# Local attention and FFN stack on one Trainium2 core: exponentials in two halves, v copied last, splits ahead of the sums, another order of banks

## The diff under test

On ScalarE the eight exponentials of a unit are issued in two halves of four, with the copy of the FFN's transposed input (k=1) or of the next tile (k=2) between them instead of ahead of them. The copy of v (`v_out`) goes to the end of the slot, behind `z_out` and, in k=3, behind the third Gelu and the table load for Exp; in k=0 it stays. On VectorE `hidden_rest` and `place_rest` (hn_lo and h_lo) go ahead of `sum_squares`. The widening's first product goes to the two ps_qk banks and its second to ps_t and ps_w, and the waits on the banks are exchanged to match.

```diff
@@ project_qk
                         if tile(i - 3):
-                            pe.wait_ge(S["u_done"], HC * (N + i - 3) + 2)
+                            pe.wait_ge(S["u_done"], HC * (N + i - 3) + 1)
@@ turn_banks_free
                     if k == 0 and tile(i - 3):
-                        pe.wait_ge(S["u_done"], HC * (N + i - 3) + 1)
+                        pe.wait_ge(S["u_done"], HC * (N + i - 3) + 2)
@@ widen
-                    if j == 1 and unit(s):
+                    if j == 0 and unit(s):
                         pe.wait_ge(S["squared"], U + s + 1)
                         pe.wait_ge(S["rot_sin"], U + s + 1)
@@ wide_banks
-            return ((ps_t, ps_w), (ps_qk[:, 0:BANK], ps_qk[:, BANK:2 * BANK]),
+            return ((ps_qk[:, 0:BANK], ps_qk[:, BANK:2 * BANK]), (ps_t, ps_w),
                     (ps_s[:, 0:BANK], ps_s[:, BANK:2 * BANK]))[j]
@@ act_stack
-                def exponentials(v):
-                    act.wait_ge(S["max_ready"], U + v + 1)
-                    wait(act, S["inverted"], U + v - 1)
-                    for h in range(HEADS):
+                def exponentials(v, half):
+                    if half == 0:
+                        act.wait_ge(S["max_ready"], U + v + 1)
+                        wait(act, S["inverted"], U + v - 1)
+                    for h in range(GROUP * half, GROUP * half + GROUP):
                         e = sc.activation(probs[:, h, :], ps_s[:, P * h:P * h + P], ACT.Exp,
                                           bias=nmax[:, v % 2, h:h + 1], accum_out=rsum[:, v % 2, h:h + 1])
-                    e.then_inc(S["exp_done"], 1)
+                    if half:
+                        e.then_inc(S["exp_done"], 1)
...
                 if unit(s - 3):
                     p_out(s - 3)
+                if unit(s - 2):
+                    exponentials(s - 2, 0)
                 if k == 1 and tile(i - 2):
                     hidden_out(i - 2)
                 if k == 2 and tile(i + 1):
                     place_tile(i + 1)
                 if unit(s - 2):
-                    exponentials(s - 2)
-                if unit(s):
+                    exponentials(s - 2, 1)
+                if unit(s) and k == 0:
                     v_out()
...
                 if wide:
                     gelu(i - 2, 2)
                     sc.activation(warm[:, 1:2], eps_t[:, 0:1], ACT.Exp)
+                if unit(s) and k:
+                    v_out()
@@ dve_stack
                 if unit(s - 3):
                     norm_z(s - 3)
+                if k == 1 and tile(i - 2):
+                    hidden_rest(i - 2)
+                if k == 2 and tile(i + 1):
+                    place_rest(i + 1)
                 if unit(s):
                     sum_squares()
...
-                if k == 1 and tile(i - 2):
-                    hidden_rest(i - 2)
                 if k == 1 and i + 2 < T:
                     enter_stats(dve, p, i + 2)
-                if k == 2 and tile(i + 1):
-                    place_rest(i + 1)
```

## The computation

```python
def _layer(x, ...):                       # twice in a stack
    h = shift_token(x)
    q, k, v = split(h @ wqkv)             # 8 heads of 64
    q = l2norm(q) * qs;  k = l2norm(k) * ksc
    q, k = rotary_xpos(q, k)
    x = x + local_attention(q, k, v) @ wo # softmax over 128 keys per window
    h = layernorm(shift_token(x)) * lg + lb
    a, g = split(h @ w1 + b1)
    return x + (a * gelu(g)) @ w2 + b2

x = x + 0.5 * stack(_layernorm(x))
x = x + causal_attention(_layernorm(x))
x = x + 0.5 * stack(_layernorm(x))
```

## Where the time went without the edit

| what | before |
|---|---|
| median of the runs | 2938.36 us |
| profiled execution, its own time | 2940.89 us |
| its span in the profile | 2939.0 us |
| PE busy | 2567.4 us (87%) |
| VectorE (DVE) busy | 1919.5 us (65%) |
| ScalarE (ACT) busy | 1701.0 us (58%) |
| GpSimd (POOL) busy | 1176.2 us (40%) |
| stretch 2400 to 2600 us, second stack: PE, DVE, ACT, POOL busy | 177.34, 136.42, 135.14, 139.16 us |
| granted TensorE clock in that stretch | 0.98 |

### One profiled run, no edit

The page is one execution under the profiler, slowest core; times in us unless marked ns, Lnnn a source line. Parts: engine busy times, 40 slices in busy tenths (PEclk is TensorE's granted clock), DMA queues, the critical chain, the costliest instruction groups (busy, mean ns, idle before and its releaser), DMA issues.

```text
span 2939.0 us, 70309 instructions
## 1 busy us (share of the span) xinstructions
PE 2567.4 (87%) x27016; PEld 2046.1 (70%) x27016; DVE 1919.5 (65%) x3364; ACT 1701.0 (58%) x4821; POOL 1176.2 (40%) x732
## 2 busy tenths in 40 slices
PE   4888988888859998999989998999878898888985
PEld 3676767677647776777767776777657677777774
DVE  5777666666456665666656665666667776666663
ACT  3666666666635554555545554555456766676663
POOL 5878767676430000000010000000088876767671
PEclk7999999999979999999999999999979999999998
DMA  4111111111010000000000000000001111111111
GB/s 116 31 33 29 27 32 28 31 27 30 20 41 9 7 4 9 9 8 7 1 13 8 7 4 13 9 7 4 1 21 31 32 28 30 27 30 29 31 29 35
DMA packets 81798, 65.28 MB, mean 22 GB/s; under 512 B 38983, under 2 KB 64371, under 8 KB 81523
## 3 DMA queue, kind: packets, MB, share of 16 engines
q1 hardware_dynamic: 81523, 61.57, 8.6%
HBM read 10.17 MB, written 2.10 MB: 4 GB/s over the span
## 4 chain that ended last, share of the span: by engine, by line
PE 69%; ACT 12%; issue 8%; DVE 7%; DMA 1%; SPq 1%; POOL 0%; DVEq 0%; POOLq 0%; ACTq 0%
PE ps_z L895 8%; PE ps_qk L862 7%; ACT probs L487 6%; PE ps_z L339 5%; PE ps_z L289 4%; PE ps_v L881 4%; PE ps_s L316 4%; PE ps_qk L245 4%; PE ps_t L356 3%; PE ps_v L245 3%; PE ps_w L920 3%; PE ps_t L326 3%; PE ps_w L911 2%; PE ps_w L925 2%; DVE ca_nmax L1216 2%
## 5 line engine op out<-in xcount | busy, mean ns | idle before, releaser
L770 POOL TENSOR_TENSOR rn<-ss,minus_half 128x16 f32<-128x16 f32 x128 | 373.7, 2919 | 149.8 <-DVE ss L659 148.5
L487 ACT ACTIVATE probs<-ps_s,nmax 128x128 f32<-128x128 f32 x1024 | 359.9, 382 | 47.6 <-DVE nmax L670 46.8
L1055 ACT COPY ca_pt<-ps_t 128x128 f32<-128x128 f32 (+3 forms) x384 | 163.2, 425 | 332.1 <-PE ps_t L881 332.1
L764 POOL TENSOR_TENSOR t<-t 128x1024 f32<-128x1024 f32 x128 | 303.6, 2372 | 107.6 <-DVE t L647 107.5
L895 PE MATMUL ps_z<-ca_pt,va 128*64 128x128 f32 x4608 | 307.2, 278 | 0.9 <-DVE ca_z L1194 0.9
L862 PE MATMUL ps_qk<-qm 64*128 64x512 f32 (+2 forms) x1152 | 278.5, 367 | 5.8 <-ACT ca_p L1079 5.8
L862 PE MATMUL ps_s<-qm 64*128 64x512 f32 (+2 forms) x1152 | 278.3, 367 | 0.0
L895 PEld LDWEIGHTS ps_z<-ca_pt,va 128*64 128x64 f32 x4608 | 246.4, 137 | 43.9 <-issue 37.5
L1305 POOL TENSOR_SCALAR xn<-x,ca_mv,ca_rstd 128x128 f32<-128x128 f32 x32 | 24.9, 793 | 620.4 <-PE ps_qk L936 620.3
L602 POOL TENSOR_TENSOR ln_ve<-ln_mv,eps_t 128x4 f32<-128x4 f32 x16 | 3.2, 201 | 638.8 <-DVE ln_mv L595 638.7
L1079 ACT ACTIVATE ca_p<-ps_qk,ca_nmax 128x128 f32<-128x128 f32 (+7 forms) x256 | 189.9, 742 | 117.5 <-DVE ca_nmax L1216 114.9
(11 more groups left out here) (194 smaller groups left out, 6957.5 us busy)
## 6 DMA issues: line engine op xcount, KB each, us to landing
v_mix<-v_cur SPq DMA_DIRECT2D x248, 128.0 KB, 2.3
m_cur<-m_sb SPq DMA_DIRECT2D x32, 256.0 KB, 2.5
h<-y SPq DMA_DIRECT2D x32, 128.0 KB
h<-y SPq DMA_DIRECT2D x32, 127.0 KB
result<-x SPq DMA_DIRECT2D x4, 512.0 KB, 4.2
x<-in_x_in SPq DMA_DIRECT2D x4, 448.0 KB, 7.2
cos_t<-in_rot_cos SPq DMA_DIRECT2D x2, 512.0 KB, 5.7
sin_t<-in_rot_sin SPq DMA_DIRECT2D x2, 512.0 KB, 6.1
```

What stands on the lines that cost most here:

```text
L487: e = sc.activation(probs[:, h, :], ps_s[:, P * h:P * h + P], ACT.Exp, bias=nmax[:, v % 2, h:h + 1], accum_out=rsum[:, v % 2, h:h + 1])
L764: g.tensor_tensor(t1[:, s % 2, :, :, :], t1[:, s % 2, :, :, :], t2[:, :, :, :], ALU.add)\
L770: g.tensor_tensor(rn[:, :], ss[:, :], minus_half[:, :], ALU.pow).then_inc(S["powered"], 1)
```

## Measured

New time over old: 0.9707, so faster.

| what | before | after |
|---|---|---|
| median of the runs | 2938.80 us (4 runs) | 2853.55 us (4 runs, 2852.37 to 2855.52) |
| span of the profiled execution | 2939.0 us | 2851.2 us |
| PE busy | 2567.4 us (87%) | 2523.7 us (89%) |
| PE idle (span less busy) | 371.6 us | 327.5 us |
| DVE / ACT / POOL busy | 1919.5 / 1701.0 / 1176.2 us | 1915.1 / 1707.9 / 1174.6 us |

The ratio is 0.9707, with a 95% interval of 0.9695 to 0.9719: 85 us faster (88 us between the spans of the two profiled executions). The causal attention between the stacks kept its length: its first and last reads of xn are 847.2 and 1810.4 us before, 803.9 and 1766.6 us after, 963 us apart in both. So each stack gave some 43 us. PE ran the same 27016 matmuls in both, yet was busy 44 us less: a matmul takes longer at the lower clock, and the clock rose. So its busy time, too, holds some of what was won.

The account below looks back on a forecast made before the run. TensorE, nearly full in the stacks, waits for ScalarE where it stands still. About 102 us at most, less 25 and 13 given back, leaves about 64; with 12 for the clock, 76 us: 2862 us, range 2825 to 2905.

Parts of the forecast that it names:

- TensorE's wait for z_t: Output projection in slots k=1 and k=2: z_t comes some 1.9 us earlier, ending 62 waits of 1.2 us.
- four exponentials and the v copy together: ScalarE, k=1 and k=2: four exponentials (1.37 us) fill idle time, v copy (0.6 us) goes behind z_t.
- its 30 waits of 1.0 us: q and k transposes wait for h_lo behind a sum of about 1.2 us; moving the sum ends 30 waits of 1.0 us.
- squares that wait for the delayed sums: Counter-case: squares wait, k copy comes as late as z_t did, gain lost: 2954 us; slower by over 0.3% had chance 0.05.
- become the next wait: Scores need the k copy, behind v copy and squares on ScalarE: 0.4 us given back in 62 slots, 25 us.
- the late v copy: In k=3 it stands between table load and squares, delaying the k copy of k=0 by 0.4 us, 32 times, 13 us.
- what the new banks give: Gain of the new order of banks, said to be used up by the late v copy's 13 us; no own size given.
- The clock: Less TensorE idle time lifts the granted clock of 0.98 in the stacks a little: 12 us estimated.
- 38 us of costs at the k copy: Given back: 25 us in 62 slots as the next wait, and 13 us in k=0 from the late v copy.

## Afterwards

### Why the prediction was right, and where it missed

**The main cause.** The gain is ScalarE's idle time in two slots of every tile. It waited 1.92 us for the transposes of the FFN's input or of the next tile, with eight exponentials ready to run behind the copy, and everything that TensorE needed for the next scores (z_t, squares, the k copy) came behind them. With the exponentials split around the copy and nothing else of the change, the kernel took 2841.73 us against 2937.84 us; with all the rest of the change and the exponentials whole, it took 2934.58 us. ScalarE's idle time ahead of the two copies fell from 152.3 us (79.2 for hn_hi, 73.1 for h_hi) to 43.2 us (30.0 and 13.2). In the chain of work that ended last, from the scores of one unit to those of the next, it is those two slots that became shorter: 10.75 to 9.36 us and 11.77 to 10.75 us. With the split alone both became 1.39 us shorter (the second went to 10.38 us), as much as four exponentials take (1.37 us). A smaller part, some 13 us, is TensorE's clock, which over 24 whole tiles no longer fell to its lower level.

- *TensorE's wait for z_t, the operand of the output projection, was said to be worth 62 times 1.2 us (73 us).* It fell by 67.6 us, from 72.9 to 5.3. This term, which carries the forecast, was right, and a little small as the price of the idle time: each of these slots became 1.39 us shorter with the split alone, not 1.2.
- *It was put down to four exponentials and the v copy together.* Only the exponentials mattered: with the v copy back ahead of z_t the kernel took 2852.63 us against 2853.55, and without the split the new place gave next to nothing, since ScalarE's chain runs without a gap up to the k copy, whichever copy is first in it.
- *h_lo, the low part of the next tile's input that VectorE makes from ScalarE's h_hi, was said to be held by the sum of squares, and its 30 waits of 1.0 us to vanish (29 us).* This step failed, in sign too. The wait fell by 3.9 us (31.2 to 27.3), and it fell as far, to 26.2 us, with the split alone and nothing moved on VectorE. h_lo is held by ScalarE's h_hi, in whose shadow the sum had run (before, the sum and its clamp ended at 2523.75 and h_lo began at 2523.83, just as h_hi was done). Moved behind h_lo, the sum holds up ScalarE's next squares and with them the k copy. With the sums put back ahead of hn_lo and h_lo the changed kernel took 2835.76 us, 18 us less. The piece from which I expected 29 us costs 18. Its mechanism, squares that wait for the delayed sums, was named in the prediction as the way to a loss, but not in the sum.
- *The k copy was said to become the next wait and to give back 0.4 us in 62 slots (25 us).* With the split alone it gave back almost nothing: the scores' waits at issue, for q_t and for k_t were 24.1 us in sum before and 26.8 us with the split, because the k copy stands in the same chain as z_t and moved with it. So the split was worth more than the wait for z_t: 96 us. In the whole change the same three waits were 72.2 us. Part of that only came over from the q and k projection, whose wait at issue fell from 25.1 to 2.8 us; most of the rest goes with the delayed sums: with the sums ahead of hn_lo and h_lo again, the waits of both together were 57.5 us instead of 75.0.
- *In slot k=0 the late v copy was to cost 0.4 us a tile (13 us), which was to use up what the new banks give.* The sum took off the 13 us without having counted the banks' gain, a slip of mine. The step from slot 3 to slot 0 became 0.24 us shorter instead (13.59 to 13.35), about 7 us over 31 tiles, and either piece does it without the other.
- *The clock was estimated at 12 us.* That was about right. Leaving out the first and last tiles of each stack, 12 whole ones remain in each. Before, 14 of these 24 held a stretch at the lower clock and took 0.9 to 1.2 us longer than the others, 13 us in sum; after, none did. That this is TensorE's idle time, and not the split as such, was shown by filling its waits in slots 2 and 3 with superfluous transposes and nothing else: the clock of the stacks rose from 0.98 to 1.00, as in the changed kernel, and the 13 us went. The time fell by 7 us net (ratio 0.9978, 0.9968 to 0.9988): at the starts and ends of the stacks, slots became 7 us longer in sum.

So the forecast 76 us stand against 85, but by errors that offset each other: h_lo's 29 us that never came, against 38 us of costs at the k copy that came only in part and for another reason. Added up from the starts of the scores in the two profiles, these 24 whole tiles lost 74 us of the 88 us between the spans. In 18 of them the slots lost 2.6 us a tile (46.8 to 44.1). In six early ones, where the sums behind h_lo do more harm, they lost 2.1 us (46.8 to 44.7). That makes 60 us, and the stretches at the lower clock are the other 13. The remaining 14 us lie at the starts and ends of the stacks, with no one cause shown.

The Trainium skill, page "TensorE: Matmul & The Clock Gate", section "Terms", takes the penalty of the clock gate as the time at the lower clock times the share of pulses left out. In each of the 14 tiles before that held such a stretch, the granted clock was short by 1.7 us in sum (one less the clock, times the time), so by that rule they would give an estimate of 24 us. They took 0.9 to 1.2 us longer each, 13 us in sum. Here the rule is too high; that the rest of the slowed work lay off the path is likely, but no run isolated it. The same page's sentence that "activity releases the throttle" agrees with the trace: ahead of a fall at 2529 us TensorE was busy for only 1.89 of the 4 us from 2524 to 2528, and the idle rest was two short waits, 0.76 us for h_lo and 1.36 us for z_t.

### What to carry to other kernels

Where an in-order engine waits for an input while work that is already ready stands behind it, move a piece of that work ahead, of about the wait's length; that pays in every slot in which this engine's chain sets the next one. Exchanging two pieces within a chain that has no gap gives nothing, however large the wait that the profile puts on one of them: look at the last consumer of the chain (here the k copy), not at the first. And before work is moved out of the way of an operation, see in the timeline whether the operation's input was there: if the work ran in the shadow of that input, moving it makes it visible.

### What the runs showed of the hardware

- A wait for two semaphores was put down to the wrong one by the profile: 37.7 us of waits of the scores "for q_t" were, in the slots that I followed in the timelines, waits for the k copy, which ended 0.56 us after the q copy (2464.86 against 2464.30).
- TensorE's granted clock can be kept at its upper level (2.4 GHz) by superfluous transposes in a wait: 0.9 us of them in 64 waits brought the stacks from 0.98 to 1.00. This bought only 0.22% net. In a stretch at the lower level (1.2 GHz) the scores took up to 1.71 us instead of 0.87, but the whole tile only 0.9 to 1.2 us more, and with the added transposes slots at the starts and ends of the stacks took longer.
- A table load of ScalarE from Gelu to Exp took 1.28 us here, with the Gelu ahead of it ended 0.02 us before it and the next activation 0.01 us behind it. The Trainium skill, page "ScalarE: Activation LUTs", section "What ACT_TABLE_LOAD costs", adds a drain of about 1.38 us to such a load; no idle or busy time of that length stands around these loads, so here the measured 1.28 us stand.
